# A new order of work in a two-layer conditioned transformer kernel: value chunks first, the last two output units by token tile, no narrow matmuls

## The chip, the cores and the metric

The kernel runs on all 8 cores of one Trainium2 chip. Each core computes one of the 8 batch elements by itself; the cores exchange nothing. The metric is the device time of one execution in microseconds, set by the slowest core. TensorE (PE), VectorE (DVE), ScalarE (ACT) and GpSimd (POOL) each work through a list of instructions of their own in order; SyncE (SP) issues all transfers, also in order. They meet at semaphores. The kernel before has a median of 424.84 us.

## What is computed

For each batch element there are 224 tokens `x` of width 512, a condition vector `cond` of 512 and 750 context rows `ctx` of 512. Two blocks follow each other. Both have own attention, cross attention on the context and a feed-forward network (FFN), with 16 heads of 32 and an inner width of 2048.

```
layer 0:  xn = norm(x)*(1+gamma)+beta, gamma,beta = cond @ ln_w.T + ln_b   (anew before each of the 3 parts)
          q,k,v = xn @ qkv_w.T ; q,k = rope(q,k) ; x += attention(q,k,v) @ sa_out_w.T
          q = rope(xn @ q_w.T) ; k = rope(ctx @ k_w.T) ; v = ctx @ v_w.T
          x += attention(q,k,v) @ ca_out_w.T
          x += gelu(xn @ ffn_w1.T + b1) @ ffn_w2.T + b2
layer 1:  six modulation vectors = silu(cond) @ W_mod + b_mod   (shift, scale, gate, twice)
          x += gate_a * (attention(modulated norm(x)) @ W_proj + b_proj)
          x += attention(q of norm(x), k and v of norm(ctx)) @ W_cproj + b_cproj
          x += gate_m * (gelu_tanh(modulated norm(x) @ W_mlp1 + b) @ W_mlp2 + b)
```

## The kernel before, in words

**Phases.** There are six phases `p`: 0 own attention, 1 cross attention and 2 FFN of layer 0, and 3, 4, 5 the same of layer 1. Tokens are two tiles of 112, context rows six tiles of 125. Heads go in four groups `g` of four.

**Three passes.** Weights and activations are split into a high and a low half (`F32R`). A product is three matmuls: high by high, high by low, low by high (`three_passes`, L65 to L69). A weight chunk is 128 x 512 values, 256 KB. SP loads it raw (`ld`, L583; for the context weights `cl`, L578). ScalarE writes the high half (`wh` L1102, `cwh` L1108). The low half, raw minus high, is written by VectorE (`wl` L841, `cwl` L846) or by GpSimd (L1249, L1254); the strings `WL_ENGINES`, `CWL_ENGINES` say which, and `XL_ENGINES` says it for the low half of the normalised tokens (L924 or L1272). There are 11 slots for raw and low halves of main chunks and 8 for high halves, and 7 and 5 for context chunks. A load waits until the chunk 11 (or 7) places before it has been used (L582, L577). Chunks are loaded and split in the order of `main_stream` and `ctx_stream`.

**The events.** The work is cut into events, each a few instructions.
- `vc`: a context tile's values, 12 passes of 512 columns; `fc`: a head group's context keys for half of the columns, 12 passes of 374 or 376.
- `f`: a group's queries or keys, 12 passes of 224; `v`: a token tile's values; `k`: copies of query or key halves into stacks (L684).
- `m`: scores that only serve to find the maxima (L751, L755); `mx`: their maxima on VectorE (L1017, L1019); `t`: the maxima turned (L766); `s`: the scores (L777); `se`: their exponentials on ScalarE (L1193); `a`: attention times values, and the sums (L795, L798).
- `y`: the output projection's unit `k`, three passes for token tile 0 and three for tile 1. `u` and `dn` are FFN units: 16 inner slices, and for each the three passes for tile 0 and three for tile 1 of the second product.
- `x`, `ctx`: transposes of the normalised tokens (L655) and context rows.
- `z`: a matmul of a constant selector (128 rows, 448 columns, L816) that nobody reads.
- On VectorE, rope of the context keys is `cm`, `cs`, `cd` (products with the sine and cosine tables, a shuffle, a sum: L979, L981, L988, L994) and then the low half `cfl` (L1002); for queries and keys `fm`, `fx`, `fd`, `fl`. The context's low half is `cxl` (L930), after the high half `cxh` on ScalarE (L1132). `mod` is a product of a modulation chunk with the condition, summed (L854). `xm` is the modulation of the transposed tokens (L917), `ln` and `nrm` the norm (L882, L888), and `rs` its square root on GpSimd (L1239, L1241). `dl` is the low half of a group's attention output (L1060). `r` adds a unit's result to the residual (L1081), in phases 3 and 5 after a product with the gate (L1079).

**The order** of events on each engine is written out by hand in `ORDER`, one letter for an event (`LETTERS` decodes them), and `BANK_TABLE` gives each its bank of PSUM. The first letters of the order before are, for SP: two context weight chunks, four context tiles, the cosine table, two context tiles, the sine table, two context weight chunks, the tokens, two more chunks, the condition and the columns, then main chunks. For PE: `fc`, three `z`, three `fc`, three `vc`, `x`, `vc`, `x`, `vc` and then the `f` of phase 0. `ctx_stream` puts two key chunks first, then the four value chunks.

**Narrow matmuls.** `pause` (L639) puts one matmul of 32 rows, 32 columns of weights and 448 columns in front of each event for which `narrow` (L216) is 1: the six `vc` of layer 0. Its result is overwritten.

**Units by slice.** `y` (L719 on) and `dn` wait for the low half of their slice and its chunk, and then do tile 0 and tile 1. `chunk_used` (L466) frees a chunk after both.

## Time and profile before

| | |
|---|---|
| Median of 3 runs | 424.84 us (422.56 to 424.87) |
| The profiled execution | 423.23 us |
| Its span on the slowest core, core 4 | 421.5 us |
| Spans of the 8 cores | 415.7 to 421.5 us |
| Mean granted TensorE clock of the 8 cores | 0.983 to 0.999 |
| Matmul records | 3169 |

The profile is one execution. All times in it are from the start of the span. A matmul's record lasts longer than the distance to the next one, since matmuls are pipelined; the distance between starts is what a pass costs. A granted clock of 1.00 is 2.4 GHz and one of 0.50 is 1.2 GHz.

### The profile page before, as it was taken

How to read it: one execution, taken by the hardware profiler on the slowest of the kernel's cores; microseconds unless marked ns; L12 is line 12 of the kernel's file. 1: busy time of each engine (PE TensorE's matmuls, PEld its weight loads, DVE VectorE, ACT ScalarE, POOL GpSimd, SP SyncE). 2: the span in 40 equal slices, each digit the busy share in tenths (PEclk: the TensorE clock that was granted, in tenths of full speed). 3: DMA queues.
4: the chain of work that ended last, by engine and by line, in shares of the span. 5: the costliest groups of instructions: out<-in, count | busy, mean ns of one | idle time of the engine just before them, and what ended most of it. 6: DMA issues, size and time to landing. Idle time of an engine off the chain costs nothing.

```text
span 421.5 us, 8680 instructions; the slowest of 8 cores (415.7 to 421.5 us)
## 1 busy us (share of the span) xinstructions
PE 390.6 (93%) x3169; PEld 319.8 (76%) x3169; DVE 325.7 (77%) x776; ACT 268.5 (64%) x551; POOL 134.6 (32%) x135
## 2 busy tenths in 40 slices
...
GB/s 198 306 197 195 232 189 176 167 210 179 246 134 187 200 3 2 100 92 213 220 273 253 282 123 154 272 67 2 182 177 124 137 2 2 101 71 195 188 99 44
DMA packets 33210, 65.21 MB, mean 155 GB/s; under 512 B 4272, under 2 KB 5040, under 8 KB 33168
## 3 DMA queue, kind: packets, MB, share of 16 engines
...
q8 instruction: 25, 0.41, 0.4%
...
## 4 chain that ended last, share of the span: by engine, by line
PE 75%; DVE 10%; DMA 6%; ACT 4%; issue 3%; POOL 1%; SPq 0%; DVEq 0%; ACTq 0%
PE ps L67 15%; PE ps L69 14%; PE ps L68 14%; PE ps L777 6%; PE ps L751 6%; PE ps L795 6%; PE ps L798 5%; DMA sb_raw<-main 4%; PE ps L684 2%; PE ps L766 1%; DMA sb_ctx_raw<-ctxt 1%; DVE sb_res L1081 1%; PE ps L755 1%; DVE sb_raw L854 1%; POOL sb_rs L1241 1%
## 5 line engine op out<-in xcount | busy, mean ns | idle before, releaser
L1249 POOL TENSOR_TENSOR sb_w_lo_parts<-sb_raw,sb_w_hi_parts 128x512 fp32r<-128x512 f32 x76 | 100.1, 1337 | 212.8 <-ACT sb_w_hi_parts L1102 212.6
L1102 ACT ACTIVATE sb_w_hi_parts<-sb_raw 128x512 fp32r<-128x512 f32 x112 | 66.4, 628 | 24.1 <-DMA sb_raw<-main 17.2
L1193 ACT ACTIVATE sb_pt<-ps 125x448 f32<-125x448 f32 (+1 forms) x128 | 61.4, 549 | 13.2 <-PE ps L777 11.3
L67 PE MATMUL ps<-sb_xh,sb_w_hi_parts 128*128 128x224 f32 x224 | 62.4, 279 | 4.2 <-POOL sb_xl L1272 2.6
L1017 DVE TENSOR_REDUCE sb_shift<-ps 112x1 f32<-112x376 f32 x128 | 61.5, 541 | 4.6 <-PE ps L751 4.2
L68 PE MATMUL ps<-sb_xl,sb_w_hi_parts 128*128 128x224 f32 x224 | 61.8, 276 | 0.0
L69 PE MATMUL ps<-sb_xh,sb_w_lo_parts 128*128 128x224 f32 x224 | 61.8, 276 | 0.0
L67 PEld LDWEIGHTS ps<-sb_xh,sb_w_hi_parts 128*128 128x128 f32 x224 | 43.4, 194 | 6.9 <-issue 4.4
L68 PEld LDWEIGHTS ps<-sb_xl,sb_w_hi_parts 128*128 128x128 f32 x224 | 43.4, 194 | 0.7
L777 PE MATMUL ps<-sb_qst,sb_kstc 99*125 99x224 f32 (+1 forms) x256 | 42.4, 283 | 1.1 <-ACT sb_qst L1185 0.7
L69 PEld LDWEIGHTS ps<-sb_xh,sb_w_lo_parts 128*128 128x128 f32 x224 | 43.4, 194 | 0.0
L841 DVE TENSOR_TENSOR sb_w_lo_parts<-sb_raw,sb_w_hi_parts 128x512 fp32r<-128x512 f32 x36 | 28.4, 802 | 18.7 <-ACT sb_w_hi_parts L1102 18.6
L777 PEld LDWEIGHTS ps<-sb_qst,sb_kstc 99*125 99x125 f32 (+1 forms) x256 | 35.3, 185 | 6.6 <-ACT sb_pt L1193 1.6
L751 PE MATMUL ps<-sb_kstc,sb_qst 96*112 96x376 f32 x128 | 36.8, 368 | 0.7 <-ACT sb_qst L1170 0.5
L798 PE MATMUL ps<-sb_pt,sb_ones 125*32 125x224 f32 (+1 forms) x512 | 35.9, 352 | 0.0
L67 PE MATMUL ps<-sb_ch,sb_cw_hi_parts 128*128 128x374 f32 (+1 forms) x64 | 23.0, 360 | 12.6 <-DVE sb_cl L930 12.1
L1185 ACT ACTIVATE sb_qst<-ps 3x448 fp32r<-3x448 f32 x32 | 16.9, 535 | 18.9 <-PE ps L766 18.5
L67 PE MATMUL ps<-sb_w_hi_parts,sb_qst 128*112 128x512 f32 x64 | 25.5, 398 | 2.5 <-DVE sb_qst L1066 1.2
L1049 DVE RECIPROCAL sb_rec<-ps 128x224 f32<-128x224 f32 x16 | 24.8, 1551 | 2.6 <-PE ps L798 2.6
L751 PEld LDWEIGHTS ps<-sb_kstc,sb_qst 96*112 96x112 f32 x128 | 21.4, 184 | 6.6 <-DVE sb_shift L1017 2.2
L69 PE MATMUL ps<-sb_w_hi_parts,sb_qst 128*112 128x512 f32 x64 | 25.3, 395 | 0.0
L68 PE MATMUL ps<-sb_w_lo_parts,sb_qst 128*112 128x512 f32 x64 | 25.2, 394 | 0.0
...
## 6 DMA issues: line engine op xcount, KB each, us to landing
...
```

The source lines that it names most:

```text
L67: pe.matmul(out, a_hi, b_hi, start=first, stop=False)
L68: pe.matmul(out, a_hi, b_lo, start=False, stop=False)
L69: return pe.matmul(out, a_lo, b_hi, start=False, stop=last)
L751: mm = pe.matmul(to[0:TP, 0:HALF], qst[0:STACK, g % 2, j, q * TP:(q + 1) * TP], kstc[0:STACK, g % 3, j, c0:c0 + HALF], start=True, stop=True)
L777: mm = pe.matmul(to[0:kp, k * N:(k + 1) * N], keys[0:STACKM, g % (3 if cross else 2), j, kt * kp:(kt + 1) * kp], qst[0:STACKM, g % 2, j, : ...
L795: pe.matmul(to[HD * j:HD * (j + 1), 0:N], vals[0:kp, kt, HD * h:HD * (h + 1)], probs(p, g, c)[:, j, k, :], start=(kt == 0), stop=(kt == ti ...
L798: mm = pe.matmul(to[HD * j:HD * (j + 1), N:2 * N], ones[0:kp, 0:HD], probs(p, g, c)[:, j, k, :], start=False, stop=(kt == tiles - 1), skip ...
L841: dve.tensor_tensor(lo, raw(i), f32(hi), ALU.subtract).then_inc(s.w_lo_dve, 1)
L1017: dve.tensor_reduce(shift[:, u // 4, u // 2 % 2, to:to + 1], b[0:TP, 0:HALF], AX.X, ALU.max).then_inc(s.max_free, 1)
L1102: act.activation(split_chunk(c)[0], raw(i), ACT.Copy).then_inc(s.w_hi, 1)
L1193: act.activation(probs(p, g, c)[:, j, :, :], bank(("s", p, g, c, j))[0:kp, 0:2 * N].rearrange("p (a n) -> p a n", a=2), ACT.Exp, scale=SCA ...
L1249: pool.tensor_tensor(lo, raw(i), f32(hi), ALU.subtract).then_inc(s.w_lo_pool, 1)
```

## The change

- `ctx_stream` gives the four value chunks of layer 0 first, then its four key chunks; layer 1 is as before.
- The orders of all five engines, the bank table and the engine strings are new. SP now starts: two value chunks, two context tiles, two value chunks, a context tile, the condition, a tile, the columns, a tile, the first key chunk, the tokens, the last tile, eight main chunks, the two tables. PE starts: four `vc`, five `z`, two `fc`, two `x`, `vc`, `z`, `vc`, `z`, four `f`. There are 44 `z` where there were 35. Of the low halves of main chunks VectorE writes 41 (36 before) and GpSimd 71 (76).
- Up to the last `dl` of phase 0 VectorE writes no low half of a main chunk (two before; two more stood behind it); in phase 2 it writes 26 (18 before). The last two `cfl` of layer 0's group 3 move behind phase 0's last unit.
- `narrow` and `pause` are gone, and with them six matmuls.
- `turns` gives the order of `(slice, tile)` in a `y` or `dn` event. For `y` it is as before. The last two `dn` units do slice 14 and 15 of tile 0, and then slice 14 and 15 of tile 1. `turn` finds the count at which a slice or tile is done.

```diff
 def ctx_stream():
-    return [c for layer in range(2) for c in
-            [("fc", layer, 0), ("fc", layer, 1)] + [("vc", layer, k) for k in range(KT)] + [("fc", layer, 2), ("fc", layer, 3)]]
+    values = [[("vc", layer, k) for k in range(KT)] for layer in range(2)]
+    keys = [[("fc", layer, g) for g in range(NG)] for layer in range(2)]
+    return values[0] + keys[0] + keys[1][:2] + values[1] + keys[1][2:]
...
     SP="""
-CCXXXXTXXTCCxCCckwwwwwwwwLwCwwwLLLLLLLLLLLwwwwwwCwwLLLwwLLLLLLLLwLwwZRwwwwbwwwwwwwwwwwwwCLCLZRwwCwwwwwwwLCLCCLLwCwwwwwwwwwwwwwwwwwwwwwwwwwwwwwwwwwwww
+CCXXCCXcXkXCxXwwwwwwwwTTwwwwwwCCwCwwwwwLLwLLLLLLLLLLwwwwRLLLLLLLLLLLLRZwwwwwwwwwwwwbwLwwwwCZCwLwCwwwCLwwwLwLLCwwwwwCwwCwwwwwwwwwwwwwwwwwwwLwwwwwwwwwww
...
     PE="""
-FzzzFFFVVVxVxVffffkkFkkFmmmmVkkkkfmmtfsfftFFssskmmkkktvsvtmmmmsskskkkatmmmtmssattsssssszaayyyyzzzzzzzzzzzxzxzzzfffkkmmmmmmmzzkkmmmmmmmmftmmmmsmmstmmmm
+VVVVzzzzzFFxxVzVzffffkkfFkkkkmmFmmfkkFttFssmsfsmmFkmvfkkFtkmvtsmmsmskkskkatmtmmmsatssssstassyazyyyzzzzzzzzzzzzzzxxzzzzzfffzkzzmmmmmkmmmmmkmmmmfzmmmktm
...
-def narrow(e):
-
-    return int(e[:2] == ("vc", 0))
+def stage_units(kind):
+
+    return KT if kind == "y" else FC
+
+
+def turns(e):
+
+    n, last = stage_units(e[0]), dict(y=0, dn=2)[e[0]]
+    if e[2] < n - last:
+        return [(e[2], i) for i in range(TT)]
+    j = TT * (e[2] - n + last)
+    return [(k, i) for i in range(TT) for k in range(n - last, n)][j:j + TT]
...
+        def turn(c, i):
+
+            for j in range(stage_units(c[0])):
+                if (c[2], i) in turns((c[0], c[1], j)):
+                    return at((c[0], c[1], j), TT, turns((c[0], c[1], j)).index((c[2], i)))
+
...
-            return (s.u_full, at(c)) if kind == "u" else (s.dn_done, at(c, TT))
+            return (s.u_full, at(c)) if kind == "u" else (s.dn_done, turn(c, TT - 1))
...
-            def pause(e, to):
-                if narrow(e):
-                    need(s.act_const, PICKS)
-                for _ in range(narrow(e)):
-                    pe.matmul(to[0:HD, 0:2 * 7 * HD], selector[0:HD, 0:HD], selector[0:HD, :], start=True, stop=True)
-
...
                 elif kind == "dn":
-                    _, p, f = e
-                    need(s.g_lo, at(("ul", p, f)))
-                    need(*chunk_ready(e))
-                    hi, lo = split_chunk(e)
-                    for i in range(TT):
-                        to = claim(e, i) if f == 0 else bank(("dn", p, 0), i)
+                    _, p, j = e
+                    for f, i in turns(e):
+                        need(s.g_lo, at(("ul", p, f)))
+                        need(*chunk_ready(("dn", p, f)))
+                        hi, lo = split_chunk(("dn", p, f))
+                        to = claim(e, i) if j == 0 else bank(("dn", p, 0), i)
...
                     if p % 3 == 2:
-                        dve.wait_ge(s.dn_done, at(("dn", p, FC - 1), TT, i))
+                        dve.wait_ge(s.dn_done, turn(("dn", p, FC - 1), i))
```

## Rows read from the trace of the kernel before

**Rows 1.** Windows, core 4: stretch, length, busy PE, PEld, DVE, ACT, POOL, PEclk, DMA, GB/s
```profile
0.00:12.14 12.14, 0.00 (x0) 0.03 (x1) 4.15 (x8) 7.16 (x15) 3.85 (x13) 1.00 0.82 208
40.90:98.60 57.70, 55.85 (x464) 46.53 (x464) 55.19 (x152) 42.18 (x90) 21.15 (x17) 1.00 0.69 189
98.60:175.60 77.00, 72.76 (x716) 55.47 (x715) 71.78 (x185) 50.43 (x104) 23.07 (x24) 0.96 0.53 130
182.60:234.00 51.40, 47.63 (x303) 41.00 (x304) 33.74 (x75) 32.11 (x65) 12.81 (x9) 1.00 0.84 225
234.00:365.70 131.70, 130.28 (x1210) 105.15 (x1209) 105.40 (x246) 90.88 (x189) 39.00 (x36) 1.00 0.42 122
372.70:416.60 43.90, 43.88 (x288) 38.07 (x288) 20.51 (x34) 28.03 (x58) 21.41 (x15) 1.00 0.42 132
```

**Rows 2.** Timeline of PE, first passes and the first narrow matmul: start, duration, what
```profile
12.14 0.65 PE L67 MATMUL ps<-sb_ch,sb_cw_hi_parts 128*128 128x374 f32 x1 [12.14 <-DVE sb_cl L930]
...
16.02 1.32 PE L816 MATMUL ps<-sb_selector 128*128 128x448 f32 x3
...
17.76 0.41 PE L69 MATMUL ps<-sb_ch,sb_cw_lo_parts 128*128 128x376 f32 x1
...
23.52 0.33 PE L69 MATMUL ps<-sb_ch,sb_cw_lo_parts 128*128 128x376 f32 x1
23.77 0.38 PE L643 MATMUL ps<-sb_selector 32*32 32x448 f32 x1
24.09 0.50 PE L67 MATMUL ps<-sb_cw_hi_parts,sb_ch 128*125 128x512 f32 x1
24.42 0.39 PE L68 MATMUL ps<-sb_cw_lo_parts,sb_ch 128*125 128x512 f32 x1
24.65 0.40 PE L69 MATMUL ps<-sb_cw_hi_parts,sb_cl 128*125 128x512 f32 x1
```

**Rows 3.** High and low halves: timeline, and single lines with min/median/max in ns
```profile
7.25 0.62 ACT L1132 ACTIVATE sb_ch<-sb_ctx_raw 128x500 fp32r<-128x500 f32 x1 [2.28 <-DMA sb_ctx_raw<-ctxt]
...
L930 DVE TENSOR_TENSOR sb_cl<-sb_ctx_raw,sb_ch x6: 668/674/1755, 9.1 to 13.9; 128x500 fp32r<-128x500 f32 x6
...
L854 DVE CUSTOM_DVE_ANT_0 sb_raw<-sb_raw,sb_cond_row x24: 631/684/691, 28.7 to 137.2; 128x512 f32<-128x512 f32 x24
...
237.37 2.53 POOL L1249 TENSOR_TENSOR sb_w_lo_parts<-sb_raw,sb_w_hi_parts 128x512 fp32r<-128x512 f32 x2
...
237.43 2.76 DVE L888 TENSOR_SCALAR sb_xa<-sb_res,sb_mv,sb_rs 112x512 f32<-112x512 f32 x1 [0.44 <-POOL sb_rs L1241]
```

**Rows 4.** Timeline of DVE, modulated tokens and last low half of phase 0
```profile
37.87 0.93 DVE L917 TENSOR_SCALAR sb_xm<-ps,sb_mod 128x224 f32<-128x224 f32 x2 [2.38 <-PE ps L655]
...
96.20 0.39 DVE L1060 TENSOR_TENSOR sb_xl<-ps,sb_xh 128x224 fp32r<-128x224 f32 x1
```

**Rows 5.** Windows, core 4, the first 20 us; last column GB/s
```profile
0.00:20.00 20.00, 7.86 (x30) 7.76 (x31) 8.33 (x16) 9.76 (x20) 4.13 (x14) 1.00 0.89 248
```

**Rows 6.** Groups of DVE by shape, one of rope's four operations: busy us, mean ns
```profile
L979 DVE TENSOR_TENSOR sb_gate<-ps,sb_sin 128x374 f32<-128x374 f32 x4 | 2.2, 541 | 1.8 <-PE ps L69 1.8
```

**Rows 7.** Windows of core 3 and of core 4, 110 to 120
```profile
core 3: us, PE busy (x) PEld busy (x) DVE busy (x) ACT busy (x) POOL busy (x), PEclk, DMA share, GB/s
110.00:120.00 10.00, 8.87 (x45) 5.76 (x45) 9.74 (x27) 6.11 (x12) 1.27 (x1) 1.00 0.63 207
...
core 4: us, PE busy (x) PEld busy (x) DVE busy (x) ACT busy (x) POOL busy (x), PEclk, DMA share, GB/s
110.00:120.00 10.00, 8.88 (x34) 7.21 (x34) 9.71 (x27) 5.97 (x11) 1.27 (x1) 0.67 0.73 226
```

**Rows 8.** Waits between 182.6 and 234: who for whom, us in total, times, longest
```profile
ACT sb_w_hi_parts L1102 <- DMA sb_raw<-main: 12.1, 11, 3.3
...
DVE sb_raw L854 <- DMA sb_raw<-main: 2.6, 1, 2.6
PE ps L67 <- DVE sb_qst L1066: 2.5, 3, 1.3
```

**Rows 9.** Timeline of DVE, first and last of the four last operations
```profile
415.99 0.70 DVE L1079 TENSOR_TENSOR ps<-ps,sb_gate 112x512 f32<-112x512 f32 x1 [3.62 <-PE ps L69]
...
418.06 0.69 DVE L1081 TENSOR_TENSOR sb_res<-sb_res,ps 112x512 f32<-112x512 f32 x1
```

More of the change, by code:

```diff
@@ L125 @@
+xxXqqfhFfjfhhFmmjmmmmmmmMtmmmTmmmmmtMmTmmmmmmmFtMmmfjTmmmhqmmFMtqqTjmmmmmoOmmmmDmmmmmtMTmmmMmmtmTmmmmmmmmmmmtMmtMTTLLQLLLLoONNDNNoONNoDqOccDccccrrllnn
+xxXqqwuwuwwuwwuJqqwuwqbwwJquuwwwqwwWquqwwuuuwqwqwwuwquwwuququqwwrQrllnnxxXwJJjjjjmmwmjwtTmtTjmmmmttTTqQqqqgjJmmqqtjmmtqTTommJmmtTOtToOwGDbDoOoDOqDrrll
+nnxxXXjWjmmmmmmmmmmMmmmmmmttMTjTJjmmJmmmmmmmmtMmTmmmmmMtTmmmmmmmmmMmmmmmmoOmttTMDTmmmmmmmmMtTmmmmmmmmMtToOoObDDgoODrrllnnGxxXwuuwwwuuwwwuwuuuuuwuuuwub
+uuwrr
 """,
     ACT="""
-KcWWcccccCWWWWCKKKVVVxxwVwWwwfCfkkCwwwkfkVwwwfKwkkkVktwWstCCffssskktfkkvCfsCvtsskskkkwttssttssdsssswwwdddwwwxxfWkkwfSkktstWssssssfswsssWskftsktWssssss
@@ L131 @@
+sssfswwwkkksCktwtwsstwddtsssssswddVVVwxxWfkfVkkkwwwwCffCttsssssssssssstkkstssssssskdssssttkwwsssssstswwsssstsssssssssssssdddwwxxwwwwuwuuuwuwwuwuwwwwww
+wuwwwuuuwwwuuwwwuuwu
 """,
     POOL="""
-WWWllxxwwWwwwwwwwwWwwwwwllxwwwWWwwwwwWwWLwwllxwwwwwwwwWllwwwwwwwwwwwwwwwwllWwwwwwwwwwwwllxwwwwwwwwwwwwwww
+WWllxxwwwwwWwwwwWWwwwwwwwwwwllxwwWWwwwWWWwwwwLllxwwwwWllwwxwwwwwwwwwwwllwwwwwwwwwwwllxwwwwwwwwwwwwwww
 """,
```

56 lines of the change are left out of this document (23 added, 33 removed).

## The prediction

> **What bounds the kernel now.** I cut the span at the ends of its stages and asked for the busy time in each stretch [rows 1]: shares over the whole program hide which engine is the limit where. The reader is to see five kinds of stretch.
> - 0 to 12.14: TensorE does nothing; it waits for the first context tiles (load, high half on ScalarE, low half on VectorE).
> - 40.90 to 98.60 (own attention of layer 0) and 98.60 to 175.60 (its cross attention): VectorE is busy 55.19 of 57.70 and 71.78 of 77.00. VectorE is the bound there.
> - 182.60 to 234.00 (FFN of layer 0): TensorE 47.63 of 51.40, VectorE only 33.74, the DMA engines 0.84. The 3.8 us that TensorE lacks come from chunks that arrive late.
> - 234.00 to 365.70 (attention of layer 1) and 372.70 to 416.60 (its FFN): TensorE is busy all but 1.4 of 175.6 us.
> - From 416.60 on: the last two output tiles.
> After this view I read the order of time around the first pass, the two boundaries and the end, then who waited for whom in the first FFN.
>
> **The sum** is made against the profiled run, 423.23 us with a span of 421.5. The median of the runs is 424.84, 1.6 above it; I take the sum off the median.
>
> **Part 1, the start.** Now TensorE begins with 24 key passes that need three context tiles, and has work at 12.14 [rows 2]. The first value projection needs one context tile and, one after the other, four value chunks. The load queue is turned for this: the value chunks go from places 11 to 15 to places 1, 2, 5 and 6, the two rope tables from 7 and 10 to behind eight weight chunks. Tile 0's high half starts at 7.25 and takes 0.62, a low half takes 0.67: 8.6 is the floor. That low half took up to 1.76 [rows 3], which gives 9.7. I take 9.0, nearer the typical row: chunk splits alternate between POOL (1.27) and VectorE (0.7), and passes come in threes of 0.43.
> The clock: twelve passes of 374 columns and then warm-ups run from 12.14 at 0.32 each; from about 17.8 on a pass takes 0.175 (33 of them to 23.52) [rows 2]. So TensorE ran 5.6 us at the level of 1.2 GHz; I keep 5.6. A value pass has 512 columns: 0.32 x 512/374 = 0.43 at the lower level, 0.23 at the upper [rows 2]. From 9.0: 13 passes to 14.6, the other 35 of 48 to 22.7, five warm-ups 1.0, 24 key passes 4.2: 27.9. Eight transposes, estimated at 0.7, then VectorE's second modulation operation, 0.93: it ends at about 29.8. Before it ended at 38.8 [rows 4]. That is 9.0 earlier.
> The eight modulation chunks must be there by then. With all that stands ahead of the last of them 5.7 MB go in, at the 248 GB/s of the first 20 us [rows 5] by about 23. The tables, 0.75 MB more, come at about 26 and are first used at 29.8. It just fits.
> But from there to the last low half of the attention's output (96.20 plus 0.39 before, [rows 4]) VectorE has more to do. Three rope sets of four operations that lay ahead of that point lie behind it: 12 x 0.54 = 6.5 [rows 6]. Two weight splits go to POOL (1.3) and one product with the condition moves past the end (0.7, [rows 3]). Net 4.5 more. And VectorE waits once: after two rope sets (to 34.2) it needs the first query/key product, which now stands behind value projections 5 and 6 (24 x 0.23) and two warm-ups: 28.6 + 5.5 + 0.4 + 1.3 = 35.8, with the way between the engines 36.1. That is 1.9.
> The path gains 9.0 - 4.5 - 1.9 = 2.6. Bounds: with the wait covered and the 2.5 us that VectorE idles in this stretch now gone too [rows 1], 7.0; with a first pass at 9.7 and the lower level one microsecond longer, 2.6 - 0.7 - 0.5 = 1.4. A start that is not fed is a rival.
>
> **Part 2, no narrow matmuls.** Six of them. After the pass at 23.52 the next was due at 23.69; a narrow one came at 23.77 and the pass at 24.09 [rows 2]: 0.4 each, 2.4 us of TensorE. They are out of the sum above already, since I priced a value tile at 12 x 0.23. Where VectorE is the bound they are worth nothing by themselves.
>
> **Part 3, first boundary and cross attention.** TensorE waits at the boundary for VectorE's chain of sums and norms, with 15 warm-ups around it. Four more lie in that wait and cost nothing; if one sticks out it is 0.2. One product fewer stands ahead of the first rope work: 0.7. Two key splits come in, one between the two sums and one where VectorE waits for POOL: I take nothing, and 1.0 if both stick out. Of five more warm-ups in the first scores, against two before, the same holds.
> TensorE's granted clock there is 0.67 of full on average between 110 and 120, on another core 1.00 [rows 7]: 6.6 us at the level of 1.2 GHz, so the fall can cost 3.3 at most. More matmuls now stand ahead of it and it may not come. But VectorE was busy 9.71 of these ten microseconds on the one core and 9.74 on the other [rows 7]: it sets the pace at either level. I take 0.3, nearer nothing.
>
> **Part 4, FFN of layer 0.** Eight more weight splits go to VectorE, 0.7 against POOL's 1.27; it has 17 us free there. A chunk is then ready 0.6 sooner. The long waits are for a chunk to land, 12.1 in all on ScalarE [rows 8], and no split mends these. Two context chunks, 0.5 MB, are loaded some places later, at the edge of this stage: 2.1 us at 248 GB/s if they displace others. I take 1.0 gained, between all 3.8 gained and 2.1 lost.
>
> **Part 5, the last two output units by token tile.** Tile 0's last pass now stands three passes ahead of the end, and then six. VectorE's four operations run from 415.99 to 418.75 without a gap [rows 9]. They start 0.7 sooner and tile 1 begins at its own last pass: 0.7 off the end. The first FFN has one operation of that kind per tile, as long as three passes, so nothing there. An output unit now wants the low halves of both last slices; the second is ready before the first unit's second half.
>
> **Part 6, all other order.** In layer 1 TensorE is full and its work is the same but for two warm-ups. I take nothing, bounds 2 each way.
>
> Sum: 2.6 + 0.7 + 0.3 + 1.0 + 0.7 = 5.3. The profiled run would be 417.9, the median 424.84 - 5.3 = **419.5 us**.
>
> **A rule of the notes.** While two POOL splits ran from 237.37 to 239.90 a normalisation of VectorE took 2.76 from 237.43 on; yet none of the 24 products with the condition took over 0.69 [rows 3]. The Trainium skill, page SBUF — State Buffer, section Who interferes with whom, says that VectorE and GpSimd share one port pair, that a VectorE instruction with two SBUF inputs contends with a GpSimd one that reads SBUF, and that whichever was issued second blocks until the first is through. By that rule the first tile's low half would stand behind POOL's split of the first value chunk: that is the 9.7 of part 1, and a sum of 4.6. By the products' row it gives nothing. In the new order two POOL splits still stand at that same normalisation, so that stall neither goes nor comes.
>
> **Rivals.**
> - A, the start is not fed. If TensorE waits between the four chunks of the first value tile, the lower level may last through all four tiles: 48 x 0.43 = 20.6 instead of 13.7, 6.9 later: 426.4. For it: 13 passes hang on four splits over three engines and on five loads, with constant copies of ScalarE among them. Against: in my sum each split is there when its passes come.
> - B, slower. In the first FFN a split that VectorE has queued behind a product whose chunk has not landed waits with it. VectorE waited 2.6 us so, once, and TensorE's longest wait for VectorE was 1.3 [rows 8]. If each of the 8 added splits meets it: 8 x 1.3 = 10.4, and the 1.0 is not gained: 424.84 - 4.3 + 10.4 = 430.9. It decides from the fourth split on. Against: one such wait in the stage now, with 18 splits there.
> - C, more: the 1.9 of stage 0 is covered and all 3.8 of the FFN go: 419.5 - 1.9 - 2.8 = 414.8.
> - D, the change does nothing: what stage 0 gains is waited for again at the FFN's loads, which have their own pace: 424.8.
>
> **Chances.** Forecast 0.50 (own range 416.5 to 421.7), A 0.17, B 0.12, C 0.15, D 0.06. Leaving out B and the tails beyond C, the range is 414.5 to 426.5. A measurement of this kernel tells about 1%: faster means under 420.6, slower over 429.1. Faster: C and 0.38 of the forecast, 0.53. Slower: B, 0.12. The rest is 0.35.
>
> **What would show it.** First pass near 9; the lower level gone by 15; the first query/key product near 34.5 (40.90 now); a gap of two us in VectorE near 35; the first residual sum near 95.5 (97.96); a first FFN one us shorter; VectorE's last four operations 0.7 earlier against the last pass. The prediction is wrong if the lower level lasts past 17, if VectorE idles over three us more between 25 and 40, if the FFN grows, or if layer 1 moves by over two.

## The result, and the profile after

The changed kernel takes 418.11 us (median of 4 runs, 416.26 to 419.25), where the kernel before, run beside it, takes 423.75 (422.56 to 424.87): ratio 0.987, 95% interval 0.984 to 0.990. The forecast was 419.5. The profiled run has a span of 417.5 on its slowest core, core 6 (before: 421.5 on core 4).

Windows of the changed kernel on core 6, cut at the same events as [rows 1] (stretch, length, busy PE, PEld, DVE, ACT, POOL, PEclk, DMA, GB/s):

```profile
0.00:8.64 8.64, 0.00 (x0) 0.03 (x1) 1.18 (x4) 4.53 (x12) 4.15 (x14) 1.00 0.72 183
38.00:94.56 56.56, 54.48 (x441) 44.56 (x440) 54.90 (x150) 42.61 (x87) 20.03 (x17) 1.00 0.80 207
94.56:170.54 75.98, 71.91 (x722) 55.22 (x721) 71.77 (x187) 46.91 (x101) 24.02 (x24) 0.98 0.44 113
177.59:228.15 50.56, 47.98 (x301) 41.70 (x302) 36.08 (x82) 33.27 (x66) 5.41 (x5) 0.97 0.82 225
237.43:359.83 122.40, 120.74 (x1168) 98.14 (x1168) 99.57 (x234) 87.13 (x180) 30.00 (x26) 1.00 0.42 114
366.87:413.29 46.42, 46.42 (x288) 40.64 (x288) 18.00 (x34) 28.34 (x59) 19.53 (x15) 0.94 0.40 125
```

The reader is to see three things. TensorE starts at 8.64 and not at 12.14. The first FFN (177.59 to 228.15) is a microsecond shorter than on core 4 before. And the last FFN, 43.90 long before with TensorE never idle, is 46.42 long: TensorE is still never idle and has the same 288 matmuls, but PEclk is 0.94.

Timelines of the changed kernel, core 6. PE at the start:

```profile
8.64 0.76 PE L67 MATMUL ps<-sb_cw_hi_parts,sb_ch 128*125 128x512 f32 x1 [8.64 <-DVE sb_cl L936]
...
13.48 0.57 PE L69 MATMUL ps<-sb_cw_hi_parts,sb_cl 128*125 128x512 f32 x1
13.89 0.40 PE L67 MATMUL ps<-sb_cw_hi_parts,sb_ch 128*125 128x512 f32 x1
14.13 0.39 PE L68 MATMUL ps<-sb_cw_lo_parts,sb_ch 128*125 128x512 f32 x1
```

DVE at the first low half, the modulated tokens, the first rope work on queries, the first sum with the tokens, and the end:

```profile
7.86 0.68 DVE L936 TENSOR_TENSOR sb_cl<-sb_ctx_raw,sb_ch 128x500 fp32r<-128x500 f32 x1 [6.50 <-ACT sb_ch L1138]
...
28.25 1.77 DVE L923 TENSOR_SCALAR sb_xm<-ps,sb_mod 128x224 f32<-128x224 f32 x4
...
35.72 0.39 DVE L947 TENSOR_TENSOR sb_xm<-ps,sb_sin 128x224 f32<-128x224 f32 x1 [1.27 <-PE ps L69]
...
94.00 0.68 DVE L1087 TENSOR_TENSOR sb_res<-sb_res,ps 112x512 f32<-112x512 f32 x1
...
412.01 0.70 DVE L1085 TENSOR_TENSOR ps<-ps,sb_gate 112x512 f32<-112x512 f32 x1 [2.30 <-PE ps L69]
...
414.08 0.69 DVE L1087 TENSOR_TENSOR sb_res<-sb_res,ps 112x512 f32<-112x512 f32 x1
```

Passes come 0.43 apart up to 13.89 and 0.23 from then on: 5.3 us at the lower clock level (1.2 GHz). The modulated tokens end at 30.0 (38.8 before). VectorE waits 1.27 at 34.4 for the first query/key product. At the end the first of the four last operations starts 1.28 ahead of the end of TensorE's last pass (413.29); it was 0.59 before [rows 9].

One core is a thin sample, so I read the same events on all eight cores. Means of the profiled run, us:

| | before | after | change | forecast |
|---|---|---|---|---|
| first pass | 11.4 | 8.2 | -3.2 | |
| first query/key product | 39.5 | 33.6 | -5.9 | |
| start and own attention, to the end of y.0.3 | 97.2 | 94.1 | -3.1 | -2.6 |
| from there to the first u.2.0 (boundary, cross attention, boundary) | 83.8 | 83.2 | -0.6 | -1.0 |
| first FFN, u.2.0 to the end of dn.2.15 | 50.3 | 47.6 | -2.7 | -1.0 |
| boundary of the layers and attention of layer 1, to u.5.0 | 138.7 | 139.1 | +0.3 | 0 |
| last FFN, u.5.0 to the end of dn.5.15 | 43.9 | 45.7 | +1.8 | 0 |
| from there to the end | 5.0 | 4.3 | -0.7 | -0.7 |
| whole span, mean of the cores | 418.9 | 413.9 | -4.9 | -5.3 |

So the sum is near the forecast, but two terms are not: the first FFN gives 1.7 more than forecast, and the last FFN takes 1.8 back. The second is seen in windows around the last boundary of the changed kernel. Core 6:

```profile
359.83:363.00 3.17, 2.38 (x17) 1.94 (x16) 2.82 (x7) 0.00 (x0) 1.39 (x4) 1.00 0.44 142
363.00:366.87 3.87, 1.77 (x12) 1.17 (x12) 3.53 (x7) 1.82 (x5) 1.55 (x3) 0.81 0.00 0
366.87:370.00 3.13, 3.13 (x15) 3.13 (x16) 1.75 (x3) 0.95 (x3) 1.28 (x1) 0.50 0.00 0
370.00:374.00 4.00, 4.00 (x28) 4.00 (x28) 0.00 (x0) 2.05 (x3) 1.28 (x1) 0.72 0.35 111
```

The same of core 3:

```profile
360.00:363.36 3.36, 1.45 (x10) 1.05 (x10) 3.32 (x7) 1.80 (x5) 1.27 (x2) 1.00 0.00 0
363.36:367.00 3.64, 3.64 (x33) 3.64 (x33) 1.76 (x3) 2.07 (x4) 2.55 (x2) 1.00 0.26 68
```

Core 6 enters the FFN with the granted clock at 0.50, the 1.2 GHz level, and does 15 matmuls in 3.13 us; core 3 does 33 in 3.64. On core 3 the last FFN takes 43.86. I call this the fall: the granted clock stands at 0.50 for 3.4 or 6.8 us around the start of the last FFN. Six of the eight cores show it, none did before. Before, twelve warm-ups (`z`) stood in TensorE's wait at this boundary, now ten stand there.

### The profile page after: what moved, and what is told of

It reads as the page before. It is cut to its first block, busy times and chain, and to the rows that moved or that the text cites. A ratio compares the mean times of both kernels' runs of the same rounds, so it can differ in the third digit from the quotient of the medians.

```text
span 417.5 us, 8680 instructions; the slowest of 8 cores (411.5 to 417.5 us)
## 1 busy us (share of the span) xinstructions
PE 390.7 (94%) x3172; PEld 322.1 (77%) x3172; DVE 324.0 (78%) x779; ACT 269.4 (65%) x551; POOL 127.0 (30%) x132
## 4 chain that ended last, share of the span: by engine, by line
PE 71%; DVE 11%; ACT 6%; DMA 4%; issue 4%; POOL 2%; SPq 1%; DVEq 0%; ACTq 0%
PE ps L67 14%; PE ps L69 14%; PE ps L68 13%; PE ps L784 7%; PE ps L802 6%; PE ps L758 6%; PE ps L805 5%; DMA sb_raw<-main 3%; PE ps L693 2%; PE ps L773 1%; ACT sb_w_hi_parts L1108 1%; DMA sb_ctx_raw<-ctxt 1%; DVE sb_res L1087 1%; DVE sb_shift L1025 1%; DVE sb_xa L894 1%
## 5 line engine op out<-in xcount | busy, mean ns | idle before, releaser
L1255 POOL TENSOR_TENSOR sb_w_lo_parts<-sb_raw,sb_w_hi_parts 128x512 fp32r<-128x512 f32 x71 | 91.7, 1311 | 213.4 <-ACT sb_w_hi_parts L1108 213.4
L67 PE MATMUL ps<-sb_xh,sb_w_hi_parts 128*128 128x224 f32 x224 | 63.9, 285 | 3.3 <-POOL sb_xl L1278 2.7
L68 PE MATMUL ps<-sb_xl,sb_w_hi_parts 128*128 128x224 f32 x224 | 63.4, 283 | 0.0
L69 PE MATMUL ps<-sb_xh,sb_w_lo_parts 128*128 128x224 f32 x224 | 63.2, 282 | 0.0
L67 PEld LDWEIGHTS ps<-sb_xh,sb_w_hi_parts 128*128 128x128 f32 x224 | 44.9, 200 | 6.1 <-issue 4.0
L68 PEld LDWEIGHTS ps<-sb_xl,sb_w_hi_parts 128*128 128x128 f32 x224 | 44.9, 201 | 0.9
L69 PEld LDWEIGHTS ps<-sb_xh,sb_w_lo_parts 128*128 128x128 f32 x224 | 44.9, 201 | 0.0
L784 PEld LDWEIGHTS ps<-sb_qst,sb_kstc 99*125 99x125 f32 (+1 forms) x256 | 34.5, 185 | 7.1 <-issue 2.1
L1072 DVE TENSOR_TENSOR sb_qst<-ps,sb_qst 128x224 fp32r<-128x224 f32 x32 | 12.2, 388 | 26.7 <-ACT ps L1223 26.6
L67 PE MATMUL ps<-sb_cw_hi_parts,sb_ch 128*125 128x512 f32 x48 | 20.2, 422 | 8.6 <-DVE sb_cl L936 8.6
L1129 ACT ACTIVATE sb_xh<-sb_xm 128x224 fp32r<-128x224 f32 x24 | 9.2, 390 | 27.1 <-DVE sb_xm L923 26.7
```

What stands on the lines that cost most here:

```text
L67: pe.matmul(out, a_hi, b_hi, start=first, stop=False)
L68: pe.matmul(out, a_hi, b_lo, start=False, stop=False)
L69: return pe.matmul(out, a_lo, b_hi, start=False, stop=last)
L784: mm = pe.matmul(to[0:kp, k * N:(k + 1) * N], keys[0:STACKM, g % (3 if cross else 2), j, kt * kp:(kt + 1) * kp], qst[0:STACKM, g % 2, j, : ...
L1255: pool.tensor_tensor(lo, raw(i), f32(hi), ALU.subtract).then_inc(s.w_lo_pool, 1)
```

## The experiments

Twelve kernels in three sets of four; all kernels of a set ran on one chip, with runs of the kernel before between them. The mean over the eight cores of each profiled run, us; "falls" is the number of cores whose granted clock stood at 0.50 around the start of the last FFN. In `after_narrow` the first pass is the first value pass; its first narrow matmul runs at 3.5.

| kernel | first pass | first query/key product | end of y.0.3 | first u.2.0 | first FFN | last FFN | falls | ratio to before, interval |
|---|---|---|---|---|---|---|---|---|
| before | 11.4 | 39.5 | 97.2 | 181.0 | 50.3 | 43.9 | 0 | |
| after | 8.2 | 33.6 | 94.1 | 177.3 | 47.6 | 45.7 | 6 | 0.987, 0.984-0.990 |
| set 1: s0_only | 8.5 | 33.7 | 94.2 | 181.4 | 50.3 | 43.9 | 0 | 0.996, 0.993-0.999 |
| attn0_only | 8.4 | 33.8 | 94.3 | 180.6 | 50.2 | 43.9 | 0 | 0.995, 0.991-0.999 |
| after_narrow | 8.1 | 36.3 | 97.4 | 180.8 | 47.9 | 45.6 | 1 | 0.995, 0.992-0.999 |
| after_12z | 8.4 | 33.9 | 94.8 | 178.1 | 49.1 | 44.1 | 1 | 0.987, 0.981-0.993 |
| set 2: after_again | 8.3 | 33.6 | 94.1 | 177.4 | 48.4 | 44.4 | 2 | 0.988, 0.983-0.993 |
| after_pool_splits | 8.4 | 34.0 | 94.5 | 178.0 | 49.9 | 45.3 | 5 | 0.990, 0.987-0.994 |
| before_no_narrow | 11.8 | 37.8 | 96.1 | 180.8 | 49.8 | 44.5 | 3 | 0.996, 0.992-0.999 |
| after_12z_free_port | 8.2 | 33.9 | 94.8 | 178.3 | 48.9 | 43.9 | 0 | 0.983, 0.977-0.989 |
| set 3: before_10z | 11.4 | 40.6 | 98.0 | 182.4 | 49.6 | 46.4 | 3 | 1.002, 0.998-1.005 |
| after_14z | 8.2 | 34.8 | 95.3 | 178.9 | 48.1 | 43.9 | 0 | 0.976, 0.969-0.984 |
| after_by_slice | 8.1 | 34.4 | 94.9 | 178.4 | 46.9 | 45.8 | 6 | 0.986, 0.980-0.993 |
| after_late_start | 12.5 | 38.8 | 99.3 | 182.8 | 48.0 | 46.8 | 6 | 0.993, 0.990-0.997 |

Not every long last FFN is a fall. Two cores of `after_narrow`, all eight of `before_10z` and four of `after_late_start` had a granted clock of 0.81 for 5 to 45 us inside their last FFN, with or without a fall. The column of the last FFN has both in it, the column of falls has not.

### How much of the gain is the start, and does it last? (s0_only)

The changed order on every engine up to the end of phase 0, the order of before from there. The first lines of the lists of TensorE and VectorE against the changed kernel:

```diff
     PE="""
-VVVVzzzzzFFxxVzVzffffkkfFkkkkmmFmmfkkFttFssmsfsmmFkmvfkkFtkmvtsmmsmskkskkatmtmmmsatssssstassyazyyyzzzzzzzzzzzzzzxxzzzzzfffzkzzmmmmmkmmmmmkmmmmfzmmmktm
+VVVVzzzzzFFxxVzVzffffkkfFkkkkmmFmmfkkFttFssmsfsmmFkmvfkkFtkmvtsmmsmskkskkatmtmmmsatssssstassyazyyyzzzzzzzzzzzxzxzzzfffkkmmmmmmmzzkkmmmmmmmmftmmmmsmmst
...
     DVE="""
-cWcWcccllcWqqqnnqqqqqQxxeEdeEdfJhfhFFJjfhfFhfjjeFmmqEjetdmThmFtETdJfhJjqqmeEfmmeFdtmEhTdtjefJJFhEFTemjjmmmdtETtTqqmmqtTmmotTOqqDooOODDoOdDqqrJrllnJQnq
+cWcWcccllcWqqqnnqqqqqQxxeEdeEdfJhfhFFJjfhfFhfjjeFmmqEjetdmThmFtETdJfhJjqqmeEfmmeFdtmEhTdtjefJJFhEFTemjjmmmdtETtTqqmmqtTmmotTOqqDooOODDoOdDqqrJrJQwwlln
```

> The changed order on every engine up to the end of layer 0's first attention (y.0.3), the order of before from there on, output units by slice, no narrow matmuls. My theory, that the parts of the change add up stage by stage: y.0.3 ends near 94.1, as in the changed kernel (97.2 before), nothing of it is lost later, and the time is 423.75 - 3.1 = 420.6 us, ratio 0.993. Rival, that a stage with a pace of its own (the loads of the first FFN) takes the early start back: y.0.3 at 94.1 but the first FFN's last pass again at 231.3, time 423.7, ratio 1.000.

Measured: y.0.3 ends at 94.2, the whole 3.0 to 3.1 of the changed kernel. Then it is lost, but not where the rival put it: 16.6 us pass from there to the first maxima scores of phase 1, against 13.1 before and 13.2 after. The first u.2.0 is at 181.4, as late as before. VectorE at the seam, core 2:

```profile
95.91 0.54 DVE L1007 TENSOR_TENSOR sb_srck<-ps,sb_srck 128x376 fp32r<-128x376 f32 x1
...
96.51 1.29 DVE L846 TENSOR_TENSOR sb_w_lo_parts<-sb_raw,sb_w_hi_parts 128x512 fp32r<-128x512 f32 x2
97.71 0.69 DVE L887 BATCH_NORM_STATS2 sb_st<-sb_res 112x6 f32<-112x512 f32 x1
```

The windows of the same stretch, y.0.3 to the first maxima scores, s0_only and then the changed kernel, core 2:

```profile
94.85:111.77 16.92, 12.86 (x64) 10.28 (x63) 13.95 (x38) 3.49 (x9) 3.76 (x7) 0.80 0.83 195
```

```profile
93.60:106.67 13.07, 10.45 (x70) 8.59 (x68) 12.14 (x35) 3.10 (x8) 4.85 (x8) 1.00 0.73 193
```

Two weight splits (1.29) and a key product (0.54) stand between the sums and the norm, where TensorE waits for the norm; the wait grows and PEclk in it is 0.80 where it was 1.00. The cores tell the two apart: on core 5 the clock stays at 1.00 and the way takes 15.3, on the seven others the clock falls and it takes 16.7 to 17.0. So about 2.2 of the loss is the longer queue and 1.4 to 1.7 the clock. The start's gain is real and separate, but it only arrives if the boundary behind it is ordered for it. Neither theory had that.

### Does the first FFN gain by its own order? (attn0_only, after_pool_splits)

attn0_only takes the changed order to the end of phase 1 and that of before from there. The first FFN's part of TensorE's list against the changed kernel:

```diff
-mmssztmmmmsssmmsmmssasmmsstkkmsmaamtmsmsmmsssssmmsamsmsssmmmmkmmamkmmmmmtmatmsmmsssmmmsmsmsmsssmaststassssssaassXssssaaXXyyXXXyyFFxxFuuuuDDuDuDuDFuDuD
+mmssztmmmmsssmmsmmssasmmsstkkmsmaamtmsmsmmsssssmmsamsmsssmmmmkmmamkmmmmmtmatmsmmsssmmmsmsmsmsssmaststassssssaassXssssaaXXyyXXXyyFFxxFuuuzzDuuDuDDDuuuD
```

> The changed order through both attentions of layer 0 (to y.1.3), the order of before in the first FFN and after it, output units by slice. If the 2.7 us that the first FFN lost come from its own new order and splits, this FFN is as long as before (57.4 us from y.1.3 to dn.2.15) and the time is 423.75 - 3.7 = 420.0, ratio 0.991. Rival, that these 2.7 us come from what stands ahead of the FFN (weights that were loaded earlier): FFN 54.7 long, time 417.4, ratio 0.985. In both the last boundary has the twelve warm-ups of before, so the granted clock does not fall there.

Measured: the FFN is 50.2 long, as before (50.3): the 2.7 come from the FFN's own order. But u.2.0 comes at 180.6, ten microseconds behind y.1.3 and not seven. Core 2 shows why. POOL, then DVE, then the window from the transposes to u.2.0:

```profile
173.74 2.50 POOL L1255 TENSOR_TENSOR sb_w_lo_parts<-sb_raw,sb_w_hi_parts 128x512 fp32r<-128x512 f32 x2
```

```profile
173.81 2.72 DVE L894 TENSOR_SCALAR sb_xa<-sb_res,sb_mv,sb_rs 112x512 f32<-112x512 f32 x1 [0.44 <-POOL sb_rs L1247]
```

```profile
177.00:180.80 3.80, 3.80 (x16) 3.80 (x15) 3.28 (x8) 3.11 (x7) 1.29 (x2) 0.55 0.02 6
```

Two of GpSimd's splits start 0.07 ahead of a normalisation, which takes 2.72 where its like takes 0.55; TensorE waits 1.9 for it, its clock falls, and the twelve passes ahead of u.2.0 run at the lower level (PEclk 0.55). That is the stall of [rows 3] at another place. On three cores the clock does not fall there, and they take 9.2 from y.1.3 to u.2.0; the five on which it falls take 10.2 to 10.5. So the long normalisation alone costs 2.1, and the clock 1.0 to 1.3 on top.

after_pool_splits gives eight splits of the first FFN back to GpSimd:

```diff
-WL_ENGINES = "PPPPPPPPPPPPPPPPPPPPPPPPPPPPVVVVVVVVVVVVVVVVVPVPVVVVVVPVVPPPVPPPPVVPPPPPPVPPPPPPPPPPPPPVPVVVVVVVPPPPPPPPPVPPPPVV"
+WL_ENGINES = "PPPPPPPPPPPPPPPPPPPPPPPPPPPPPPVVVPVPPVVPPVVVVPPPVVVVVVPVVPPPVPPPPVVPPPPPPVPPPPPPPPPPPPPVPVVVVVVVPPPPPPPPPVPPPPVV"
```

> The changed kernel with eight weight splits of the first FFN given back from VectorE to GpSimd. Theory: these splits are what makes the first FFN shorter than before, since a chunk split 0.6 us sooner by an engine with nothing queued frees its raw buffer sooner and the next load goes out sooner. Then u.2.0 to dn.2.15 is 2 us longer than in after_again beside it, about 50 to 51, and the time is 2 us longer, ratio 0.992. Rival: it is the order of TensorE's work and of the loads in that stage; then the FFN stays as in after_again and so does the time, ratio 0.987.

Measured: FFN 49.9, against 48.4 in after_again beside it: 1.5 of the 2 that I expected. The ratio, 0.990 against 0.988, is inside both intervals. Windows on core 6 from u.2.0 on, ten microseconds and then to the end of the FFN, after_again:

```profile
176.93:186.93 10.00, 10.00 (x74) 9.21 (x75) 7.02 (x17) 7.67 (x15) 0.00 (x0) 1.00 0.70 141
186.93:225.97 39.04, 36.60 (x228) 31.52 (x227) 28.77 (x65) 24.97 (x51) 4.67 (x4) 1.00 0.96 250
```

and after_pool_splits:

```profile
177.48:187.48 10.00, 9.35 (x68) 8.47 (x69) 6.93 (x14) 7.47 (x15) 3.75 (x3) 1.00 0.46 119
187.48:226.30 38.82, 37.37 (x235) 32.22 (x234) 29.66 (x61) 25.55 (x51) 13.43 (x11) 1.00 0.96 262
```

The loss is made in the first two microseconds, and not by a slower split. POOL, DVE and PE of after_pool_splits, core 6:

```profile
177.29 1.44 POOL L1254 TENSOR_TENSOR sb_w_lo_parts<-sb_raw,sb_w_hi_parts 128x512 fp32r<-128x512 f32 x1
...
176.83 2.14 DVE L929 TENSOR_TENSOR sb_xl<-sb_xm,sb_xh 128x224 fp32r<-128x224 f32 x2
...
179.03 0.37 PE L67 MATMUL ps<-sb_xh,sb_w_hi_parts 128*128 128x224 f32 x1 [0.65 <-DVE sb_xl L929]
```

The first split that GpSimd got back starts 0.2 ahead of VectorE's last low half of the tokens, which takes 1.47 (0.38 in after_again). TensorE waits for it in the middle of u.2.0, which ends 2.48 after its start and not 1.57, on every core. In all kernels the transfers stand nearly still in the three microseconds before u.2.0, under 10 GB/s, since the slots are full. A load goes out when TensorE is through with the chunk whose slot it takes (`chunk_used`), so all loads behind it start 0.9 later. That is the stall of the normalisation once more, and 0.9 of the 1.5; the other 0.6 is less than the FFN of the changed order differs from execution to execution.

So this run does not show that the eight splits make the FFN shorter. The loads speak against it: from the tenth microsecond of the FFN on they run at 246 to 248 GB/s in the five kernels with the FFN order of before, at 255 to 264 in the eight with the changed one, and at 258 here, with the splits given back (means of the cores). Over all executions the FFN with the changed order and splits took 46.9 to 49.1 (mean of eight: 48.1), with those of before 49.6 to 50.3 (mean of five: 50.0). So the change is worth 1.9 here, and the 2.7 of the first profile had 0.8 of luck in the pace of the loads. Which part of the new order makes it stays open: the order of TensorE's units, which is also two warm-ups shorter here, or that of the loads. No run turns one of them alone.

### The narrow matmuls (after_narrow, before_no_narrow)

```diff
+def narrow(e):
+
+    return int(e[:2] == ("vc", 0))
...
                     _, layer, i = e
                     to = claim(e)
+                    pause(e, to)
                     need(s.ctx_lo, at(("cxl", layer, i)))
```

> The changed kernel with the six narrow matmuls put back, each ahead of one of the first six value projections. As I priced them, 0.4 us each and worth nothing where VectorE is the bound. In the new order four of them lie ahead of the first key passes and all six ahead of the first query/key product, so my theory now: xm and the first query/key product 1.6 to 2.4 later, and y.0.3 too, time 418.11 + 2 = 420.1, ratio to before 0.991. Rival, that VectorE's own queue is the bound from the first context tile on: first product later but y.0.3 unchanged, 418.1, ratio 0.987.

Measured: the first query/key product at 36.3 where after_12z beside it has 33.9, and y.0.3 at 97.4 against 94.8: 2.4 and 2.5 later. It looks like six of 0.4 each, but it is not. The first of the six runs at 3.5, while TensorE waits for the context, and costs nothing. With one in front a value projection at the upper clock level takes 3.28 us, and 2.78 without one (in before and before_no_narrow too): 0.5 each, and five of them. All of it stands on the path.

before_no_narrow is the kernel before with one line changed:

```diff
-    return int(e[:2] == ("vc", 0))
+    return 0
```

> The kernel before without its six narrow matmuls, nothing else. My forecast priced them at 0 where VectorE is the bound: ratio 1.000, y.0.3 at 97.2. Rival: after_narrow showed y.0.3 3.2 us later with them in the changed order, so they stand on the path; if they do in the order of before too, y.0.3 ends 1 to 2.4 earlier, time 422, ratio 0.995.

Measured: the first query/key product 1.8 sooner than in the first profile of before (which is not of this set), y.0.3 at 96.1 and not 97.2, ratio 0.996 with an interval of 0.992 to 0.999. The time without them is about 1.9 us less, between 0.4 and 3.4. So they cost something in the old order too, and the step "worth nothing by themselves" fails.

### What the first pass is worth (after_late_start)

```diff
-                    need(s.ctx_lo, at(("cxl", layer, i)))
+                    need(s.ctx_lo, at(("cxl", layer, i if layer or i else 2)))
```

> The changed kernel, but its first value projection waits for the third context tile and not for the first; nothing else moves. It asks what a microsecond at the first pass is worth at the end of the stage. My sum let every microsecond of TensorE's start through to VectorE's queue and then took 4.5 off for work that only changes its place: first pass at 9.9 (8.3 now), first query/key product and y.0.3 later by the same 1.6, ratio 0.991. Rival: the four value chunks, not the tiles, are what is late; then the passes behind the first wait less, the first key pass comes only 0 to 0.5 later, and the ratio stays 0.988.

Measured: the third tile's low half is later than I took it to be, so the first pass comes at 12.5. The timeline of PE, core 0:

```profile
12.57 0.76 PE L67 MATMUL ps<-sb_cw_hi_parts,sb_ch 128*125 128x512 f32 x1 [12.57 <-DVE sb_cl L936]
```

Against after_by_slice in the same set that is 4.4 later, the first query/key product is 4.4 later and y.0.3 is 4.4 later; against after_14z it is 4.3, 4.0 and 4.0. A microsecond at the first pass is a microsecond at the end of the stage: my theory holds, the rival falls.

### The last two output units (after_by_slice)

```diff
-    n, last = stage_units(e[0]), dict(y=0, dn=2)[e[0]]
+    n, last = stage_units(e[0]), dict(y=0, dn=0)[e[0]]
```

> The changed kernel with the last two output units taken slice by slice again, as before. My forecast priced the turn at 0.7 us off the end. Then the way from dn.5.15 to the end is 4.9 us as before (4.2 to 4.3 in the changed kernel), VectorE's last four operations again without a gap, ratio 0.989. Rival: the last low half or the store sets the end in both; then 4.2 stays.

Measured: 4.9 from the last pass to the end, against 4.3 in every kernel with the turn. The term is 0.7, as forecast. The ratio could not show it, 0.986 with an interval 0.013 wide.

### The clock at the last boundary (after_12z, after_again, before_10z, after_14z)

```diff
-mamssmmsstkmmkmamsmtmmmmmsmmasmsmmsssmsmmkssssmaamttmkmmssmmmmasmsmsmstmmssmmmasssssstaasssssssasssaayyyygzzzzzzzxzxzzuuuuuDDuDuDDuuuDDuDuuDDuDDuuDDDD
+mamssmmsstkmmkmamsmtmmmmmsmmasmsmmsssmsmmkssssmaamttmkmmssmmmmasmsmsmstmmssmmmasssssstaasssssssasssaayyyygzzzzzzzzxzxzzzuuuuuDDuDuDDuuuDDuDuuDDuDDuuDD
+DD
```

> The changed kernel with two more warm-ups at the last boundary (twelve as before, here 8 + 1 + 3). Theory: the ten warm-ups of the changed kernel leave TensorE too little to do in that wait, so its granted clock falls to the lower level on most cores; with twelve it stays up, the last FFN (dn.5.15 minus u.5.0) takes 43.9 on every core and not 46.4, and the time is 418.11 - 1.8 = 416.3, ratio to before 0.982. Rival, that the fall comes from the place of the matmuls around the wait (the lone x and the order of the last products), not from their number: fall stays, 418.1, ratio 0.987.

> The changed kernel once more, as the standard for the runs beside it: the first profiles came from another call, and the pace of the loads in the first FFN differs between calls (the FFN of the changed order took 47.6 us there and 49.1 in the run with twelve warm-ups). Theory: ratio to before 0.987, the last FFN (u.5.0 to dn.5.15) near 46 us on more than half of the cores and 43.9 on the others. Rival: the fall of the clock at the last boundary was a matter of that one execution; then all cores show 43.9.

Measured: with twelve, seven of eight cores take 43.9; the last FFN is 44.1 in the mean. But the ratio, 0.987, is that of the changed kernel. And after_again, the changed kernel once more, shows the fall on two cores and not on six (core 2: 46.57), so one and the same program differs from core to core and from execution to execution (perhaps also from chip to chip), and a single profile can't price it. Hence the two runs that turn the number alone. In before_10z one warm-up of the first eight and one of the last four is out:

```diff
-mmamtkmmmmmmatmsmmssmssmmsmmsaksssssmamtmkmmmsstamsmssmmmssmmamtmsmsmsssatssasssssssasssaayyyygzzzzzzzzxxzzzzuuuuDDuuDDuuDDuuuDDDuuDuDDuuDDDD
+mmamtkmmmmmmatmsmmssmssmmsmmsaksssssmamtmkmmmsstamsmssmmmssmmamtmsmsmsssatssasssssssasssaayyyygzzzzzzzxxzzzuuuuDDuuDDuuDDuuuDDDuuDuDDuuDDDD
```

> The kernel before with ten warm-ups at the last boundary and not twelve (7 + 3, not 8 + 4), nothing else. So far the granted clock fell in the last FFN on 16 of 32 cores of the four kernels with ten warm-ups there and on 4 of 48 of the six with twelve. If the number is what decides, the fall comes here too, on three to five of eight cores, each of which takes 45.4 to 46.6 us from u.5.0 to dn.5.15 and not 43.9: time up by 1 to 2, ratio 1.003. Rival: the new order of layer 1 is what invites it; then no core of this kernel shows it, ratio 1.000.

> The changed kernel with fourteen warm-ups at the last boundary (9 + 1 + 4). If the number decides, no core shows the fall, all take 43.9 us for the last FFN, and the way from y.4.3 to u.5.0 stays at 7.0 us, since all stand in TensorE's wait: 1 to 2 us under the changed kernel's 0.987 to 0.988, ratio 0.984. Rival: the extra ones stick out and delay the first product of the FFN by 0.2 to 0.7; then the gain is eaten, ratio 0.986.

after_14z has nine, one and four in place of seven, one and two. Windows around the boundary, before_10z, core 7:

```profile
370.00:374.20 4.20, 1.83 (x11) 1.25 (x12) 3.14 (x7) 1.80 (x5) 1.89 (x3) 0.88 0.01 2
374.20:378.00 3.80, 3.79 (x18) 3.80 (x19) 0.41 (x2) 1.09 (x3) 0.00 (x0) 0.50 0.00 0
378.00:382.00 4.00, 4.00 (x29) 4.00 (x29) 1.52 (x4) 3.47 (x7) 0.00 (x0) 0.75 0.39 131
```

Core 0 of the same run does not fall; it has 0.81 later, from 384 to 389:

```profile
370.00:384.00 14.00, 12.47 (x93) 11.25 (x92) 7.72 (x15) 11.12 (x23) 5.27 (x5) 1.00 0.40 119
384.00:389.00 5.00, 5.00 (x30) 4.47 (x29) 1.96 (x2) 2.87 (x8) 4.41 (x4) 0.82 0.62 207
```

And after_14z, core 4:

```profile
362.00:366.90 4.90, 2.87 (x17) 1.81 (x15) 4.24 (x10) 1.75 (x5) 2.56 (x5) 1.00 0.08 28
366.90:372.00 5.10, 5.05 (x45) 5.08 (x46) 1.81 (x3) 3.49 (x6) 2.57 (x2) 1.00 0.29 96
```

In before_10z three of eight cores fall (3, 4 and 7), inside the three to five that I expected. The order of layer 1 there is that of before, so the new order is not needed for the fall; before_no_narrow, with twelve and the order of before, has it on three cores too. But all eight last FFNs of before_10z are long, 44.6 to 48.8, since all eight cores have a granted clock of 0.81 for 4.9 to 15.1 us, starting between 381 and 391. Where that comes alone it costs 0.7 to 0.9 (cores 0 to 2) or 2.1 (5 and 6), by which I estimate 1.4 of the 2.5 that the mean grew.

Over all profiled runs: ten warm-ups, 29 of 56 core runs fall; twelve, 4 of 48; fourteen, 0 of 8. In the changed order alone it is 26 of 48, 1 of 16 and 0 of 8; in that of before 3 of 8 with ten and 3 of 32 with twelve, too few to tell. With ten it also differs between the sets: 1 of 8, 7 of 16 and 15 of 24. A fall alone costs 1.5 to 1.6 us where the lower level lasts 3.4 us and 2.6 to 3.2 where it lasts 6.8. The extra warm-ups cost nothing: from the end of y.4.3 to u.5.0 it is 7.02 or 7.03 us with ten, twelve and fourteen. In whole time the fall is less clear. before_10z is at 1.002 (0.998 to 1.005) where its last FFN grew by 2.5, 0.6%. after_14z, 0.976 (0.969 to 0.984), is the lowest ratio of all, 417.91 us beside 426.41, and its interval ends where that of the first pair begins (0.984). But after_12z gained nothing on after_again, and after_by_slice beside after_14z reaches down to 0.980. The counts say that more warm-ups make the fall rarer in the changed order, but they come from two executions with twelve and one with fourteen (beside it after_by_slice has the fall on six cores, after_14z on none); what that is worth in the median is not settled closer than 0 to 1%.

### The stall at the layer boundary (after_12z_free_port)

The twelve warm-ups of after_12z, and on GpSimd the low half of the tokens ahead of two weight splits:

```diff
     POOL="""
-WWllxxwwwwwWwwwwWWwwwwwwwwwwllxwwWWwwwWWWwwwwLllxwwwwWllwwxwwwwwwwwwwwllwwwwwwwwwwwllxwwwwwwwwwwwwwww
+WWllxxwwwwwWwwwwWWwwwwwwwwwwllxwwWWwwwWWWwwwwLllxwwwwWllxwwwwwwwwwwwwwllwwwwwwwwwwwllxwwwwwwwwwwwwwww
```

> The changed kernel with the twelve warm-ups at the last boundary and with GpSimd's two weight splits (places 58 and 59) moved behind its low half at the boundary of the two layers. Theory: nrm.3.1 takes 0.55 us and not 2.76, since GpSimd is idle beside it; dn.2.15 to the first f.3.0.K shrinks from 9.3 to 9.8 us to about 7.3, and the last FFN stays at 43.9 on every core: 2.2 + 1.8 = 4 us under after_again, ratio 0.978. Rival 1: the long normalisation has another cause and stays: 1.8 under after_again. Rival 2: it becomes short, but the boundary waits for the two splits, which now stand behind the low half, or for weights: gain of the boundary under 0.5.

The stall is still in the changed kernel, POOL and DVE on core 6:

```profile
231.56 2.54 POOL L1255 TENSOR_TENSOR sb_w_lo_parts<-sb_raw,sb_w_hi_parts 128x512 fp32r<-128x512 f32 x2
```

```profile
231.63 2.76 DVE L894 TENSOR_SCALAR sb_xa<-sb_res,sb_mv,sb_rs 112x512 f32<-112x512 f32 x1 [0.45 <-POOL sb_rs L1247]
```

With the splits moved, core 6: the twelve normalisations (min/median/max in ns), then DVE and POOL behind them:

```profile
L895 DVE TENSOR_SCALAR sb_xa<-sb_res,sb_mv,sb_rs x12: 541/546/549, 24.7 to 361.2; 112x512 f32<-112x512 f32 x12
```

```profile
233.76 2.15 DVE L931 TENSOR_TENSOR sb_xl<-sb_xm,sb_xh 128x224 fp32r<-128x224 f32 x2
235.83 1.77 DVE L848 TENSOR_TENSOR sb_w_lo_parts<-sb_raw,sb_w_hi_parts 128x512 fp32r<-128x512 f32 x1
```

```profile
234.23 2.82 POOL L1256 TENSOR_TENSOR sb_w_lo_parts<-sb_raw,sb_w_hi_parts 128x512 fp32r<-128x512 f32 x2
```

Measured: no normalisation takes over 0.55 on any core, so the cause is shown. The boundary shrinks from 9.5 (after_again) to 8.5, not by 2.2, since TensorE spends the wait on context passes that it has to do anyway. And the attention behind it grows by 0.9: VectorE's low halves take 2.15 for two (1.06 in the changed kernel) and a split 1.77 (0.68 to 0.69), now beside the same two GpSimd splits. Net nothing: to the end of y.3.3, 59.3 in both. It is the second rival, by a way that it did not name: the stall moved. The page SBUF — State Buffer of the Trainium skill, section Who interferes with whom, puts it so: "Issue order, not op shape, decides who blocks." The trace agrees for these three forms: each of the long ones started 0.07 to 0.21 after a GpSimd split (VectorE's second low half at 234.44 beside the split from 234.23, its split at 235.83 beside that from 235.62).

## Why the prediction was right, and where it was not

- **Start and own attention, 2.6 forecast, 3.1 measured, in part by luck.** The path was right: the first pass comes at 8.2 (forecast 9.0), the first query/key product at 33.6 (34.5), and after_late_start shows that what the first pass gains reaches y.0.3 one to one. But the terms, in means of the cores, are not 9.0 - 4.5 - 1.9. The modulated tokens come 7.9 sooner (37.5 to 29.6); I had taken 9.0 from core 4, the latest of the eight. VectorE's work behind them grew by 4.3 (55.3 to 59.6; 4.5 forecast), and its idle time by 0.8, not 1.9 (its wait for the product went from 0.2 to 1.2). Another 0.3 comes at the last product. Two misses of 1.1 cancel.
- **The narrow matmuls, wrong.** I wrote "Where VectorE is the bound they are worth nothing by themselves". after_narrow gives 2.5, before_no_narrow 1.1 at y.0.3. VectorE is the bound of the stage from its first query/key product on, but that product hangs on TensorE's queue, and five of the six stand ahead of it; in the kernel before the sixth comes behind it, at 51. Each costs 0.5 and not 0.4. The sum did not suffer, since it priced the new start without them: of the 3.1, the narrow matmuls carry 1.1 to 2.5.
- **First boundary and cross attention, 1.0 forecast, 0.6 measured.** Inside its bounds. s0_only shows what I had left out: two splits and a product between sums and norm cost 3.5, of which 1.4 to 1.7 is the fall of the clock that they bring. I had priced such a thing at 1.0. The fall to the lower level between 110 and 125, of which I wrote "it may not come", came on all eight cores (before: on seven).
- **First FFN, 1.0 forecast, 1.9 over all executions, 2.7 in the first.** The term was mis-sized. attn0_only shows that the gain is that of the FFN's own order and splits. I had put it on eight chunks that are ready 0.6 sooner; after_pool_splits does not bear that out, since 0.9 of its 1.5 is a stalled low half that the kernel before has not got, and its loads keep the pace of the changed order. What makes the loads faster stays open. Rival B, splits that wait behind products, did not come.
- **Layer 1, 0 forecast, 2.1 lost in the mean, 2.5 in the last FFN of the slowest core.** This is the step that failed: "its work is the same but for two warm-ups. I take nothing". The two were the point. The last FFN alone lost 1.8. With ten and not twelve the clock falls on 26 of 48 core runs of the changed order, with twelve on 1 of 16. By the mark that I had set, layer 1 moving by over two, this part of the prediction was wrong in the first execution; in after_again, with two falls, layer 1 lost 0.7.
- **The tail, 0.7 forecast and measured**, and shown by after_by_slice.
- **The rule weighed.** By it the first low half would have been blocked and the first pass come at 9.7. But in the new order that low half starts first, at 7.86, and GpSimd's split at 8.35; it took 0.68 on all eight cores. In the kernel before the split started first on all eight, and the low half took 1.75 to 1.76. So the rule holds, and what I had wrong was who starts first. My row against it proved nothing: in the kernel before none of the 24 products with the condition lies over 0.15 us beside a GpSimd weight split, on any core. The normalisation shows one thing more: it ends at 234.39 on core 6, and the second of the two splits at 234.10, so it waited for both.

The medians differ by 5.6 us and the means of the profiled cores by 4.9, against 5.3 forecast. That this is so near is in part luck: the first FFN gained 1.7 more than forecast and layer 1 lost 2.1 that I had put at nothing.
